# The last stage of an attention and mixture-of-experts kernel: seven row buffers, and another split of its three operations over VectorE and GpSimd

## The edit

There are seven buffers for the rows, in a tile of their own, instead of four in a tile that was used earlier for padding rows. VectorE now multiplies all first rows of a batch in place with the gate, which is repeated along the row by a stride of zero, then waits for ScalarE's scaled second rows and adds them. GpSimd adds that sum to the tokens. ScalarE's work is as before. Loads run seven batches ahead.

```diff
-        AHEAD = 4
-        y_in = y_buf[:, 0:AHEAD * G * K * D].rearrange("p (a g k d) -> p a g k d", a=AHEAD, g=G, k=K)
+        AHEAD = 7
+        y_rows = sb("y_rows", [P, AHEAD * G * K * D])
+        y_in = y_rows[:].rearrange("p (a g k d) -> p a g k d", a=AHEAD, g=G, k=K)
...
-                sp.wait_ge(out_sent[r], 16 * NB // AHEAD)
+                sp.wait_ge(out_sent[r], 16 * len(range(r, NB, AHEAD)))
...
                 pool.wait_ge(first_added, j + 1)
-                pool.wait_ge(y1_gated, j + 1)
-                pool.tensor_tensor(some(x_all, j), some(x_all, j), y_in[:, j % AHEAD, :, 1], ALU.add).then_inc(both_added, 1)
+                pool.tensor_tensor(some(x_all, j), some(x_all, j), y_in[:, j % AHEAD, :, 0], ALU.add).then_inc(both_added, 1)
...
-                dve.wait_ge(y_rows_in[j % AHEAD], j // AHEAD * 16 + 16)
-                for g in range(G):
-                    last = dve.scalar_tensor_tensor(x_all[:, j * G + g, :], y_in[:, j % AHEAD, g, 0],
-                                                    gate[:, 0, j * G + g:j * G + g + 1], x_all[:, j * G + g, :],
-                                                    ALU.mult, ALU.add)
-                last.then_inc(first_added, 1)
+                r = j % AHEAD
+                gates = gate[:, 0, j * G:(j + 1) * G].unsqueeze(2).to_broadcast([P, G, D])
+                dve.wait_ge(y_rows_in[r], j // AHEAD * 16 + 16)
+                dve.tensor_tensor(y_in[:, r, :, 0], y_in[:, r, :, 0], gates, ALU.mult).then_inc(y0_gated, 1)
+                dve.wait_ge(y0_gated, j + 1)
+                dve.wait_ge(y1_gated, j + 1)
+                dve.tensor_tensor(y_in[:, r, :, 0], y_in[:, r, :, 0], y_in[:, r, :, 1], ALU.add).then_inc(first_added, 1)
```

More of the change, by code:

```diff
@@ L216, in gat_moe @@
         y_rows_in = [sem(f"y_rows_in{i}") for i in range(AHEAD)]
-        y1_gated, first_added, both_added = sem("y1_gated"), sem("first_added"), sem("both_added")
+        y0_gated, y1_gated, first_added, both_added = sem("y0_gated"), sem("y1_gated"), sem("first_added"), sem("both_added")
         out_sent = [sem(f"out_sent{i}") for i in range(AHEAD)]
```

## The computation

```python
def _L0_ffn_ref(x, Wg, bg, W1, b1, W2, b2):
    ...
    gate_logits = xf @ Wg + bg
    top_w, top_i = jax.lax.top_k(gate_logits, TOP_K)
    top_w = jax.nn.softmax(top_w, axis=-1)
    w_dense = jnp.sum(jax.nn.one_hot(top_i, E, dtype=xf.dtype) * top_w[..., None], axis=1)
    out = jnp.zeros_like(xf)
    for e in range(E):
        h = jax.nn.gelu(xf @ W1[e] + b1[e], approximate=False)
        out = out + w_dense[:, e:e + 1] * (h @ W2[e] + b2[e])
    return out.reshape(B, L, D)
x = x + _L0_gnn_ref(_layernorm(x, axis=-1), adj, L0_gnn_W, L0_gnn_a)
x = x + _L0_ffn_ref(_layernorm(x, axis=-1), L0_ffn_Wg, L0_ffn_bg, L0_ffn_W1, L0_ffn_b1, L0_ffn_W2, L0_ffn_b2)
```

## Where the time went without the edit

| | |
|---|---|
| time, median of 3 | 547.6 us (547.39 to 547.81) |
| the profiled execution: its time, its span | 546.35 us, 544.6 us |
| first load of the last stage issued | 502.25 us |
| VectorE in the last stage, 64 instructions | 31.7 us busy |
| GpSimd in the last stage, 16 instructions | 20.7 us busy, 1296 ns each |
| ScalarE in the last stage, 64 instructions | 20.4 us busy |
| load of 512 KB, store of 256 KB, issue to landing | 5.2 us, 5.5 us |

### One profiled run, no edit

The page is one execution under the profiler, slowest core; times in us unless marked ns, Lnnn a source line. Parts: engine busy times, 40 slices in busy tenths (PEclk is TensorE's granted clock), DMA queues, the critical chain, the costliest instruction groups (busy, mean ns, idle before and its releaser), DMA issues.

```text
span 544.6 us, 7677 instructions
## 1 busy us (share of the span) xinstructions
PE 399.4 (73%) x1726; PEld 282.2 (52%) x1726; DVE 291.6 (54%) x1161; ACT 302.6 (56%) x631; POOL 318.4 (58%) x352
## 2 busy tenths in 40 slices
PE   1547665665698977887998989899999999991000
PEld 1446555565565755564565656466666666650000
DVE  4367676777665865565468463233323332321796
ACT  2579674746587684883775424344444444430553
POOL 5011266767473077547767767777777775555454
PEclk9977766666688998997999999999999999996555
DMA  6644433433483252444464457866667675411997
GB/s 207 207 154 137 132 107 102 151 111 108 127 263 107 79 164 98 131 159 126 132 188 140 151 174 232 275 199 200 208 209 206 186 227 168 160 39 54 306 375 235
DMA packets 73756, 91.66 MB, mean 168 GB/s; under 512 B 8456, under 2 KB 53168, under 8 KB 73712
## 3 DMA queue, kind: packets, MB, share of 16 engines
q1 hardware_dynamic: 64624, 72.42, 43.1%
q0 software_dynamic: 9088, 18.76, 10.1%
HBM read 60.02 MB, written 31.13 MB: 167 GB/s over the span
## 4 chain that ended last, share of the span: by engine, by line
PE 48%; DVE 20%; ACT 13%; issue 7%; DMA 6%; POOL 2%; SPq 2%; POOLq 0%; ACTq 0%; DVEq 0%
PE bank L1081 20%; PE bank L1070 6%; PE bank L1072 5%; PE bank L1073 5%; DMA y_buf<-y_dram 4%; ACT att L523 3%; ACT xn L479 3%; PE bank L1091 3%; PE bank L1054 3%; PE bank L989 2%; DVE x_all L939 2%; PE bank L1000 1%; DVE stats L792 1%; ACT L556 1%; ACT act_h L556 1%
## 5 line engine op out<-in xcount | busy, mean ns | idle before, releaser
L397 POOL DMA_INDIRECT y_dram<-y_sb,dest x156 | 151.1, 969 | 59.3 <-issue 45.5
L425 POOL DMA_INDIRECT rows_dram<-pay,row_i x128 | 126.3, 987 | 92.5 <-DVE pay L660 56.1
L1081 PE MATMUL bank<-act_h,w_now 128*128 128x512 f32 x312 | 156.8, 606 | 14.1 <-DVE yT L886 14.0
L556 ACT ACTIVATE act_h<-bank,b_cols 128x512 f32<-128x512 f32 x156 | 106.4, 687 | 102.8 <-PE bank L1073 101.3
L1070 PE MATMUL bank<-xT_hi,w_now 128*128 128x512 f32 x156 | 84.0, 539 | 10.9 <-ACT act_h L556 10.2
L1081 PEld LDWEIGHTS bank<-act_h,w_now 128*128 128x128 f32 x312 | 57.9, 191 | 45.4 <-issue 19.2
L868 DVE TENSOR_TENSOR xT_lo<-bank,xT_hi 128x512 fp32r<-128x512 f32 x39 | 26.9, 690 | 87.0 <-ACT xT_hi L546 87.0
L1072 PE MATMUL bank<-xT_lo,w_now 128*128 128x512 f32 x156 | 62.3, 399 | 0.0
L1073 PE MATMUL bank<-xT_hi,w_now 128*128 128x512 f32 x156 | 62.2, 399 | 0.0
L886 DVE TENSOR_SCALAR yT<-bank,b_cols 128x512 f32<-128x512 f32 x39 | 29.3, 751 | 50.1 <-PE bank L1081 44.9
L976 PE MATMUL bank<-ident,xn 128*128 128x128 f32 x64 | 15.5, 388 | 37.9 <-ACT xn L479 37.9
(11 more groups left out here) (149 smaller groups left out, 670.5 us busy)
## 6 DMA issues: line engine op xcount, KB each, us to landing
w_now<-w_dram SPq DMA_DIRECT2D x39, 512.0 KB, 4.9
xg<-rows_dram SPq DMA_DIRECT2D x39, 260.0 KB, 3.3
w_now<-in_L_ffn_W_dram SPq DMA_DIRECT2D x39, 256.0 KB, 2.8
y_buf<-y_dram SPq DMA_DIRECT2D x16, 512.0 KB, 5.2
x_all<-in_x_dram SPq DMA_DIRECT2D x16, 256.0 KB, 4.3
adj_ring<-in_adj_dram SPq DMA_DIRECT2D x16, 256.0 KB, 4.1
w_dram<-y_sb SPq DMA_DIRECT2D x8, 512.0 KB, 3.8
out_dram<-x_all SPq DMA_DIRECT2D x16, 256.0 KB, 5.5
```

Source lines behind the costliest of these rows:

```text
L397: pool.indirect_dma_start(y_dram, bass.IndirectOffsetOnAxis(ap=dest[:, q % DESTS, t:t + 1], axis=0), y_sb[:, q % YS, t, :], None).then_inc ...
L425: pool.indirect_dma_start(rows_dram, bass.IndirectOffsetOnAxis(ap=row_i[:, k, j * G + g:j * G + g + 1], axis=0), pay[:, j % SLOTS, g, :], ...
L556: act.activation(act_h[:, i % 2, c], bank[5 + c % 2][:], ACT.Gelu, bias=column(b1_cols, which_expert, c)).then_inc(gelu_done, 1)
L1081: pe.matmul(bank[7][:], w2_now[:, q % WS, c * P:(c + 1) * P], act_h[:, q % 2, c], start=c == 0, stop=c == C - 1).then_inc(out_done, 1)
```

## Forecast, written ahead of the run

The alternation of VectorE and GpSimd was taken to bound the last stage: 1.36 + 0.8 and a few hundredths make a 2.2 us cycle; fifteen cycles after a later first addition add 1.3 us, giving 548.9 us, range 544.0 to 552.5.

## Measured

Slower: a run takes 0.97% more time than it did.

The changed kernel took 553.38 us (median of 4, 551.87 to 554.31) beside 547.7 us of the kernel before (median of 4, 547.39 to 548.96) on the same chip: ratio 1.0097, 95% interval 1.0069 to 1.0124. Slower, by 5.7 us in the medians. The profiled execution took 554.31 us, its span is 552.6 us.

The account below looks back on a forecast made before the run.

Parts of the forecast that it names:

- The direction: Whole kernel: slower, 1.3 us more at 548.9 us; chances slower 0.50, within 0.2% 0.25, faster 0.25.
- the order of events in a batch: Last stage: multiply first, GpSimd's addition waiting behind it, then VectorE's addition held up for roughly 0.8 us.
- the sum: Last stage: first GpSimd addition at 508.08, fifteen cycles of 2.2 us, last at 541.1 instead of 539.75; 1.3 us more.
- That the alternation of VectorE and GpSimd sets the cycle, and not the transfers: Last stage: VectorE held up at least 0.63 us a batch by GpSimd's 1.3 us addition; transfers close behind at 379 GB/s.
- That seven buffers only take away the waits for loads: Last stage: seven buffers remove the dip to 193 GB/s and short load waits, without shortening the alternation.
- That the multiply goes first, GpSimd waits behind it and VectorE's addition is held up in turn: Last stage, each batch: this order, with a few hundredths for GpSimd's new wait and roughly 0.8 us for VectorE's hold-up.
- the first step that failed: Last stage: VectorE's two long instructions take 1.36 us, no less than four short ones without a stall, read as 1.47.
- The 0.8: Last stage: estimated us a batch that VectorE's addition is held up, added to 1.36 for a 2.2 us cycle.
- The first batch: Start of the last stage: GpSimd's first addition begins at 508.08 instead of 507.40, as VectorE's addition now stands between.
- the second step that failed: After GpSimd's last addition begins, its 1.3 us and a store are unchanged; the sum adds only 1.3 us to the kernel.

## Afterwards

### Why the prediction was wrong

The forecast was 548.9 us, 1.3 more than before, with a range up to 552.5. Measured were 553.38 us, 5.7 more, and 550.94, 2.4 more, when the two kernels were measured again. The direction and the order of events in a batch were right. The sizes of what VectorE does in a batch were not, and the sum took the rest of the kernel for constant.

**The main cause.** The change is slower because of its split of the work. VectorE and GpSimd run largely in turn in the last stage, before and after, and VectorE's turn is now longer: its two long instructions take 1.33 us a batch from start to start where four short ones took 1.05, and the cycle went from 2.06 us, where no load was waited for, to 2.27. With the new split and the old four buffers the stage took 45.4 us, with seven buffers and the old split 40.8, with both 45.0, before 42.4. So the split costs 3 us with four buffers and 4 with seven, and the seven buffers alone would have gained 1.5. The 2.6 us of the whole change add up from fifteen cycles longer by 0.21 (3.2), a first addition of GpSimd that begins 0.9 later, and the 1.5 gained.

**That the alternation of VectorE and GpSimd sets the cycle, and not the transfers: right.** At the end of the changed stage the transfers are at 0.37 of their time and the cycle is unchanged. With half of GpSimd's addition left out, its instruction, VectorE's addition and the cycle all shrank by 0.54 us.

**That seven buffers only take away the waits for loads: right.** With the old split they made the cycles 2.06 us, where before six of fifteen were 2.28, and the stage was 1.5 us shorter. What such a wait costs was not its length: VectorE waited 0.04 to 0.81 us in the six, and each was longer by 0.22, as GpSimd then started first.

**That the multiply goes first, GpSimd waits behind it and VectorE's addition is held up in turn: right.** GpSimd's addition takes 1.26 us alone and 1.64 behind the multiply; VectorE's takes 0.69 us alone and 1.63 while GpSimd's runs. The long multiply began 0.16 us ahead of GpSimd and delayed it by 0.38 us. The short instructions of before delayed it by 0.05 (1.31 against 1.26 us).

**What VectorE does in a batch: the first step that failed.** The prediction put VectorE's two long instructions at 1.36 us, where it had read 1.47 for four short ones with little stall, so it added no work; the cycle was to grow because VectorE's addition would be held up for 0.8 us, where it read at least 0.63 before. The 0.8 comes out of neither of the workings named for it: 2.10 - 1.47 and 1.47 + 1.26 - 2.10 both give 0.63. And the batch of 1.47 us, taken as nearly free of stalls, holds one: its first instruction took 0.68 us, not 0.34. With seven buffers and the old split, four short instructions take 1.05 us from start to start, and one of them is held up by 1.01: 2.06. In the changed kernel VectorE's two take 0.68 + 0.03 + 0.69 less 0.07 of overlap, 1.33, and the addition is held up by 1.63 - 0.69 = 0.94, since it begins just as GpSimd has got through and so meets nearly its whole work: 2.27 us, not 2.2. So the term of 0.8 was too small by 0.14, but the hold-up didn't grow: it fell from 1.01 to 0.94, and VectorE's own work rose by 0.28. That the sum came out slower at all rests on two misjudged terms, a hold-up that was to grow and work that was not, and so in part on luck. From the first GpSimd addition to the last the cycles make 34.07 us, where the forecast had 33.0 and before it was 32.35.

**The first batch: nearly right.** GpSimd's first addition was to begin 5.83 us after the first load's issue, 0.68 later than before; it began at 6.02, 0.87 later, of which about 0.13 is a later start of VectorE. So the stage is 0.87 + 1.72 = 2.6 us longer, twice what was forecast.

**That all else stays as it was: the second step that failed.** The other 3.1 us of the first measurement lie ahead of the last stage. There TensorE waits at about 345 us for the last routed rows. In the profiled executions it waited 1.75 us before the change, and the granted clock stayed at 1.00; it waited 3.9 us after it, the clock fell to 0.50, and the next group took 9.9 us, not 7.2. The load of these rows was issued 1.50 us later, after a stretch at 322 us in which the clock was 0.50 and not 1.00, and took 1.14 us longer. But the kernel before spread from 546.3 to 551.8 us over 21 more executions, and the whole change measured again, with 10 executions beside 15, was 2.4 us slower in the medians, which is about the 2.6 us of the stage; and its 550.94 us lie inside the predicted range. The three times of before that stood ahead of the prediction lay within 0.4 us, and its sum names no such spread. The 3 us were most likely such chance. A cost of the change ahead of the stage of about 1 us can't be excluded: with all old tiles at their old addresses the kernel took 552.09 us, 3.2 above the kernel before, and 2.5 of it are the stage's; with the new split and the old four buffers it was 4.4 above, and 3.1 of it are the stage's. The clock fell between 317 and 322 us in all four traces that have the new split and seven buffers and in none of the other three; whether the program has a part in that stays open.

The Trainium skill, on the page "SBUF — State Buffer", section "SBUF: two separate sides", describes a pair of ports that VectorE, in an instruction with two SBUF inputs, and a GpSimd instruction that reads SBUF take as an exclusive lock, whichever starts first. By that rule the second comer should wait for the first, and the traces agree: multiply first, GpSimd 1.64 us; GpSimd first, as in a batch with a late load under the new split and four buffers, GpSimd 1.26 and the multiply 1.60. The same section of the Trainium skill adds that the lock is held for the whole instruction. The record of GpSimd's instruction overlaps 0.52 us of the multiply's and is 0.38 longer, so some 0.14 us of it passed without the wait; the measured number is the one to reckon with.

### What to carry to other kernels

Where VectorE and GpSimd pass a batch to and fro and both read two operands from SBUF, reckon with their turns one after the other, and count VectorE's time from one start to the next: by durations the four short instructions here (4 x 0.34) seem to cost as much as the two long ones (2 x 0.68), and from start to start they cost 1.05 us and 1.33. The plain sum with GpSimd's time alone is too high by a part that overlaps: 1.05 + 1.26 = 2.31 against a cycle of 2.06 us, 1.33 + 1.26 = 2.59 against 2.27, and 1.33 + 0.72 = 2.05 against 1.73 with half of GpSimd's addition. Look at who starts first: a VectorE instruction issued just ahead of GpSimd's delayed it by what was left of it less about 0.14 us (0.38 of 0.52 for the long one, 0.05 of 0.18 for the short one). Size a stall from the slowest and the typical duration of an instruction (in the kernel before 340 ns in the median and 1444 at most, which gives 1.10 us for a hold-up of 1.01), not from the mean of a stretch, which gave 0.63. Before a difference of one per cent is read, look at where two traces part, and count executions: a stage that repeats to 0.2 us can sit behind a part that varies by 5.

### What was not expected of the hardware

The same program's times spread over 5.6 us (21 executions of the kernel before), though the last stage of the changed kernel was 44.8 to 45.0 us in three traces. The part ahead of it ended at 502.25 us in the one trace of before and at 503.9 to 507.6 in the six others, and in all seven TensorE had waited at about 345 us for rows that a load brings. In the six the wait was 2.7 to 4.0 us and the first transposes after it took 1.11 or 1.12 us; in the one it was 1.75 us and they took 0.66: a wait longer by 0.9 to 2.3 us was paid a second time in the granted clock. The length of a wait alone does not decide it: at 318 to 321 us TensorE waited 2.69 us before the change and after it, and the clock stayed at 1.00 in one trace and fell to 0.50 in the other.
